# Biases and the attention residual summed in PSUM, the state carry as a slot of the scan, and new orders on all engines, in an eight-core transformer kernel

## The chip, the cores and the metric

The kernel runs on one Trainium2 chip, as one program on all 8 of its cores. No core talks to another: cores 2b and 2b+1 both work on sequence b of a batch of 4, do nearly all of the work twice, and each writes one half of the output rows. The metric is the time on the device of the slowest core, in microseconds (us), as a median over runs.

## The reference, cut to what matters

All tensors are fp32, the batch is 4, a sequence has S = 512 tokens of D = 128 features. An opening block, four layers of causal linear attention with an MLP, and a mixture of experts follow one another.

```python
h = layer_norm(hidden_states)                       # opening block
keys, values = h @ Wk.T + bk, h @ Wv.T + bv
w = exp((keys @ Wka.T + bka) / sqrt(128)); w = w / cumsum(w)
x1 = layer_norm(h_in + cumsum(w * keys) * values)   # then a +-1 weight ffn, residual, norm
for l in range(4):                                  # 16 heads of 8, chunks of the sequence
    q = elu(x @ Wq[l] + bq[l]) + 1
    k = elu(x @ Wk[l] + bk[l]) + 1
    v = x @ Wv[l] + bv[l]
    att = causal_linear_attention(q, k, v)          # sum_j<=i (q_i.k_j) v_j / (sum_j<=i q_i.k_j + 1e-6)
    x = ln(x + att @ Wo[l] + bo[l])
    x = ln(x + gelu(x @ W1[l] + b1[l]) @ W2[l] + b2[l])
x = ln(x)                                           # residual, norm, then 8 experts of 512
```

The feature map elu(z) + 1 is z + 1 for positive z and exp(z) otherwise, that is max(min(exp(z), 1), z + 1). The experts choose their 256 tokens each by the gate's softmax.

## The kernel before, in words

The sequence is cut into G = 2 groups of T = 256 tokens. One group in one layer is a unit; there are UNITS = 8 of them, u = 0 to 7, with layer u // 2 and group u % 2. Group 1 of a layer needs group 0's running sums, and a unit needs the output of the unit two before. There is no tile framework: every engine has its instructions in an order that is written out by hand, and waits on semaphores. The loop `for u in range(UNITS + 1)` of each engine runs the attention of unit u together with the MLP of unit u - 1, so each pass fills the waits of one with the work of the other.

A unit goes like this. `xT` holds the input with features on the partitions. PE projects keys, queries (both feature-major, 256 columns) and values (token-major). ACT takes exp(z + b) out of PSUM with the bias as a column, DVE takes the minimum with 1 (`k_min`, L985, `q_min`, L992) and then max(z + (b + 1), min) with the column `bias_one` (L987, L994). PE transposes the keys (`keys_to_tokens`), ACT copies them out (`keys_tm`), and PE makes the 8 chunk states as 32 x 32 products (`states`, L420). DVE masks them into `kv` (L1018), adds the last state of group 0 to the first column for group 1 (L1024), and scans them (`state`, L1027). DVE (three of four) and POOL (the last) spread the keys by head group into `keys_g` (L1006, L1293); ACT spreads the queries in four copies (L761); POOL and DVE spread the values in eight copies each (L285). PE multiplies the scores (L433, two halves), DVE masks them (`probs`, L1034). The denominators are a product of the queries and the running sum of keys (POOL, L1311), summed over heads by PE (L439) and inverted by ACT. `attend_before` (L452) and `attend_within` (L462) sum the result in PSUM, DVE divides (L1045), `output` (L471) projects it.

DVE then adds `res` (`y1`, L1051). `res` is the unit's input with tokens on the partitions plus the bias bo; POOL makes it (`block_residual` in layer 0, `residual2` later). Statistics (L878, L881), a reciprocal root on ACT (`rstd1`), normalising (L886). PE transposes (`norm1_to_features`, L480), ACT applies gamma and beta (`x1T`, L750), PE does `mlp_up` (L491), ACT the gelus (L766) with a table load before and after them, PE `mlp_down` (L501), DVE the second residual and norm, PE and ACT bring the result back to `xT` (`norm2_to_features`, L510, L786).

`keep_clock(n)` (L329) issues n matmuls of the identity whose result nobody reads. The order on PE in a middle unit is: keys, values and queries projected, 5 fillers, keys to tokens, norm1 to features of u - 1, states, mlp_up, scores first half, denominators, mlp_down, scores second half, attention, 1 filler, norm2 to features of u - 1, output. All loads are issued by SP at the start, in one fixed order; `ld_a` counts the first three of the layers' loads.

PSUM has 8 banks of 512 columns: bank 0 queries and denominators, 1 keys, 2 values, 3 and 4 the scores, 5 attention and its projection, 6 and 7 the MLP; the states use the upper halves of banks 1 to 4.

## Time and profile before

| | |
|---|---|
| median of 3 runs | 190.93 us (190.82 to 190.95) |
| profiled execution, its own time | 190.28 us |
| its span, slowest core (core 4) | 188.5 us; the cores from 185.6 to 188.5 |
| mean granted clock of core 4 | 0.946 of full speed |
| busy on core 4 | PE 166.9 us (89%), DVE 146.1 (78%), ACT 107.3 (57%), POOL 74.4 (39%) |
| chain that ended last | PE 50%, DVE 33%, ACT 7%, issue 3%, DMA 3% |

The span is the time from the first to the last instruction on a core; the execution's time is 1.8 us longer. Busy shares are means over stages with different limits. The opening block ends at about 28 us, the layers at about 150, the experts overlap and follow.

### The profile page before, as it was taken

How to read it: one execution, taken by the hardware profiler on the slowest of the kernel's cores; microseconds unless marked ns; L12 is line 12 of the kernel's file. 1: busy time of each engine (PE TensorE's matmuls, PEld its weight loads, DVE VectorE, ACT ScalarE, POOL GpSimd, SP SyncE). 2: the span in 40 equal slices, each digit the busy share in tenths (PEclk: the TensorE clock that was granted, in tenths of full speed). 3: DMA queues.
4: the chain of work that ended last, by engine and by line, in shares of the span. 5: the costliest groups of instructions: out<-in, count | busy, mean ns of one | idle time of the engine just before them, and what ended most of it. 6: DMA issues, size and time to landing. Idle time of an engine off the chain costs nothing.

```text
span 188.5 us, 6118 instructions; the slowest of 8 cores (185.6 to 188.5 us)
## 1 busy us (share of the span) xinstructions
PE 166.9 (89%) x2494; PEld 148.2 (79%) x2494; DVE 146.1 (78%) x458; ACT 107.3 (57%) x234; POOL 74.4 (39%) x169
## 2 busy tenths in 40 slices
PE   6486858699799899899899899899899999999992
PEld 6355538588798798798798798788788899999982
DVE  1388757989677987988988979979987373899954
ACT  3254343424954965956956956956936546552452
POOL 7960001751863813813814823833704334100020
PEclk9957558879999999999999999999999999999999
DMA  3999873995000000000000000000000000000000
GB/s 77 219 252 161 256 241 72 362 311 166 5 3 0 3 3 2 3 3 3 0 3 3 0 7 2 3 5 0 5 3 0 3 0 0 2 3 0 0 3 28
DMA packets 7852, 10.45 MB, mean 55 GB/s; under 512 B 1168, under 2 KB 4624, under 8 KB 7696
## 3 DMA queue, kind: packets, MB, share of 16 engines
q1 hardware_dynamic: 7824, 10.06, 19.9%
q8 instruction: 20, 0.33, 0.7%
q14 instruction: 8, 0.07, 0.1%
HBM read 9.93 MB, written 0.13 MB: 53 GB/s over the span
## 4 chain that ended last, share of the span: by engine, by line
PE 50%; DVE 33%; ACT 7%; issue 3%; DMA 3%; POOL 1%; SPq 1%; DVEq 0%; ACTq 0%
PE bank L433 8%; DVE keys_g L1006 7%; PE bank L501 7%; PE bank L550 6%; PE bank L543 5%; PE bank L452 4%; DMA x_in<-in_x 3%; PE bank L393 3%; PE bank L329 3%; PE bank L462 3%; DVE bn L878 3%; DVE k_sum L1012 2%; DVE z L886 2%; PE bank L403 2%; PE bank L439 2%
## 5 line engine op out<-in xcount | busy, mean ns | idle before, releaser
L329 PE MATMUL bank<-ident 128*128 128x128 f32 x172 | 26.8, 301 | 1.5 <-POOL ident L1244 1.5
L329 PEld LDWEIGHTS bank<-ident 128*128 128x128 f32 x172 | 24.5, 211 | 2.4 <-POOL ident L1244 1.5
L433 PEld LDWEIGHTS bank<-queries_j,keys_g 128*128 128x128 f32 x128 | 17.0, 205 | 6.3 <-DVE keys_g L1006 5.3
L433 PE MATMUL bank<-queries_j,keys_g 128*128 128x128 f32 x128 | 18.7, 293 | 3.6 <-DVE kv L1018 3.0
L285 POOL COPY values_g<-v_tm 32x64 f32<-32x64 f32 x64 | 17.4, 272 | 5.2 <-POOL qk_sum L1311 1.7
L664 ACT ACTIVATE lv<-mv,ln_eps 128x2 f32<-128x2 f32 (+1 forms) x24 | 7.1, 295 | 18.7 <-DVE mv L881 17.7
L1316 POOL TENSOR_TENSOR res<-z,rows_l 128x256 f32<-128x256 f32 x8 | 6.4, 802 | 28.3 <-DVE z L886 28.3
L851 ACT ACTIVATE hidden<-bank 128x512 f32<-128x512 f32 x16 | 9.5, 597 | 14.0 <-PE bank L543 14.0
L285 DVE COPY values_g<-v_tm 32x64 f32<-32x64 f32 x64 | 15.6, 244 | 2.0
L550 PE MATMUL bank<-we,hidden 128*128 128x128 f32 x128 | 17.1, 277 | 0.0
L543 PE MATMUL bank<-ownT,we 128*128 128x128 f32 x128 | 16.7, 276 | 0.0
L501 PEld LDWEIGHTS bank<-w,hidden 128*128 128x128 f32 x128 | 15.5, 192 | 0.9 <-ACT hidden L766 0.6
L501 PE MATMUL bank<-w,hidden 128*128 128x128 f32 x128 | 15.8, 276 | 0.2 <-ACT hidden L766 0.2
L491 PE MATMUL bank<-x1T,w 128*128 128x256 f32 x64 | 16.0, 392 | 0.0
L550 PEld LDWEIGHTS bank<-we,hidden 128*128 128x128 f32 x128 | 15.6, 192 | 0.0
L543 PEld LDWEIGHTS bank<-ownT,we 128*128 128x128 f32 x128 | 15.4, 192 | 0.0
L1006 DVE TENSOR_SCALAR keys_g<-kT,same_g 128x256 f32<-128x256 f32 x24 | 14.0, 637 | 0.0
L761 ACT ACTIVATE queries_j<-qT 32x256 f32<-32x256 f32 x32 | 13.1, 410 | 0.6
L491 PEld LDWEIGHTS bank<-x1T,w 128*128 128x128 f32 x64 | 11.5, 189 | 1.7 <-ACT x1T L750 0.2
L766 ACT ACTIVATE hidden<-bank,cols_l 128x256 f32<-128x256 f32 x32 | 12.7, 473 | 0.1
L1293 POOL TENSOR_SCALAR keys_g<-kT,same_g 128x256 f32<-128x256 f32 x8 | 4.0, 506 | 21.2 <-DVE kT L987 21.2
L1326 POOL TENSOR_TENSOR res<-z,rows_l 128x256 f32<-128x256 f32 x6 | 4.4, 726 | 19.3 <-DVE z L886 19.3
(190 smaller groups left out, 371.4 us busy)
## 6 DMA issues: line engine op xcount, KB each, us to landing
we<-in_we SPq DMA_DIRECT2D x1, 2048.0 KB, 13.8
rows_l<-in_rows_l SPq DMA_DIRECT2D x1, 1792.0 KB, 14.4
w<-in_w SPq DMA_DIRECT2D x1, 1024.0 KB, 17.7
w_qkv<-in_w_qkv SPq DMA_DIRECT2D x1, 768.0 KB, 7.5
x_in<-in_x SPq DMA_DIRECT2D x2, 128.0 KB, 4.1
w<-in_w SPq DMA_DIRECT2D x1, 256.0 KB, 5.9
w_o<-in_w_o SPq DMA_DIRECT2D x1, 256.0 KB, 15.3
rows<-in_rows SPq DMA_DIRECT2D x1, 192.0 KB, 12.6
```

The source lines that it names most:

```text
L285: return eng.tensor_copy(dst[:, :, r, :, g, :], src[:, :, :, g, :])
L329: pe.matmul(banks[bank][:, 0:128], ident[:, :], ident[:, :], start=True, stop=True)
L433: mm = pe.matmul(s_ps[i][:, k * 128:(k + 1) * 128], keys_g[:, u % 2, n, :, :], queries_j[:, u % 2, n, :, :], start=True, stop=True)
L452: pe.matmul(o_ps[q, n * C:(n + 1) * C], before, qT[q, u % 2, n * C:(n + 1) * C], start=(n == first), stop=False, skip_group_check=True)
L491: mm = pe.matmul(h_ps[f], w_1[:, layer(u), f * 128:(f + 1) * 128], x1T[:, u % 2], start=True, stop=True)
L501: mm = pe.matmul(y2_ps[:, t * 128:(t + 1) * 128], hidden[:, u % 2, f, t * 128:(t + 1) * 128], w_2[:, layer(u), f, :], start=(f == 0 and t ...
L543: mm = pe.matmul(u_ps[i % 3][:, f * 128:(f + 1) * 128], we_1[:, e, f * 128:(f + 1) * 128], ownT[:, g, :], start=True, stop=True)
L550: mm = pe.matmul(y_ps(i), h_e[:, i % 4, f * 128:(f + 1) * 128], we_2[:, i % E, f, :], start=(f == 0), stop=(f == NF - 1))
L761: act.activation(queries_j[q, u % 2, :, j, :], qT[q, u % 2].rearrange("p (n c) -> p n c", c=C), ACT.Copy).then_inc(s_qj, 1)
L766: act.activation(hidden[:, u % 2, f], h_ps[f], ACT.Gelu, bias=cols_l[:, layer(u), 6 + f:7 + f])\
L851: act.activation(h_e[:, i % 4, :], u_ps[i % 3][:, :], ACT.Gelu).then_inc(a_u, 1)
L1006: dve.tensor_scalar(keys_g[:, u % 2, :, g, :], kT[:, u % 2].rearrange("p (n c) -> p n c", c=C), same_g[:, g:g + 1], None, ALU.mult).then_i ...
```

## The change

The biases of q and k come as a one-row tensor `rows_qk`, to which DVE adds 1 once. For each unit PE first multiplies a row of it with a row of ones into the PSUM of keys and of queries (`bias_keys`, `bias_queries`) and adds the projection to that. PSUM then holds z + b + 1, ACT takes exp of it with the bias column -1, and DVE needs one operation in place of two: max(min(exp, 1), PSUM). The attention residual is summed on PE too (`residual1` on PE): a one-row matmul for bo and two matmuls of `xT` by the identity open the sum that `output` ends. `y1`, `res` of the layers below the last, `block_residual` and `residual2` on POOL are gone (DVE's `residual2` of the last layer stays); statistics and norm read PSUM. `kv` and `state` have 9 slots: slot 0 is zero in group 0 and a POOL copy of the last state in group 1, so the scan does the carry. PSUM banks are given anew and the orders of all engines change. Of the loads, one of 4 KB is put ahead of the layers'. POOL sets three more small constants. The five fillers behind the projections of the middle units become one. The core of the diff, with 8 columns of indentation taken off:

```diff
-s_ps = [banks[3], banks[4]]
-o_ps, wo_ps = banks[5][:, 0:T], banks[5][:, T:2 * T]
+s_ps = [banks[5], banks[3]]
+o_ps, wo_ps = banks[4][:, 0:T], banks[5][:, 0:T]
...
+    sp.dma_start(rows_qk[:, :, :, :], a["rows_qk"].unsqueeze(0)).then_inc(ld_b, 16)
...
+    def bias_keys(u):
+        if u == 0:
+            pe.wait_ge(v_one, 1)
+            pe.wait_ge(s_xT, 1)
+        else:
+            pe.wait_ge(s_ktm, u)
+        pe.matmul(k_ps, rows_qk[:, layer(u), 1, :], ones_row[:, :], start=True, stop=False)
     def project_keys(u):
         if u == 0:
             pe.wait_ge(ld_a, 48)
         pe.wait_ge(s_xT, u + 1)
-        if u:
-            pe.wait_ge(s_ktm, u)
-        pe.matmul(k_ps, w_qkv[:, layer(u), 1, :], xT[:, group(u)], start=True, stop=True).then_inc(pe_k, 1)
-    def project_queries(u):
+        pe.matmul(k_ps, w_qkv[:, layer(u), 1, :], xT[:, group(u)], start=False, stop=True).then_inc(pe_k, 1)
+    def bias_queries(u):
         if u:
             pe.wait_ge(s_q, u)
             pe.wait_ge(s_ld, u)
-        pe.matmul(q_ps, w_qkv[:, layer(u), 0, :], xT[:, group(u)], start=True, stop=True).then_inc(pe_q, 1)
+        pe.matmul(q_ps, rows_qk[:, layer(u), 0, :], ones_row[:, :], start=True, stop=False)
+    def project_queries(u):
+        pe.matmul(q_ps, w_qkv[:, layer(u), 0, :], xT[:, group(u)], start=False, stop=True).then_inc(pe_q, 1)
...
-        pe.wait_ge(s_kv, u + 1)
+        if i:
+            pe.wait_ge(s_kv, u + 1)
...
+    def residual1(u):
+        if u == 0:
+            pe.wait_ge(ld_r0, 16)
+        pe.wait_ge(s_p, 2 * u + 1)
+        row = rows_l[0:1, layer(u) - 1, 6, :] if layer(u) else rows0[0:1, 0, :]
+        pe.matmul(tiles(wo_ps), ones_row[:, 0:128], row.unsqueeze(1).broadcast_to([1, NT, 128]), start=True,
+                  stop=False, skip_group_check=True)
+        for t in range(NT):
+            pe.matmul(wo_ps[:, t * 128:(t + 1) * 128], xT[:, group(u), t * 128:(t + 1) * 128], ident[:, :],
+                      start=False, stop=False, skip_group_check=True)
     def output(u):
         if u == 0:
             pe.wait_ge(ld_o, 16)
         pe.wait_ge(s_att, u + 1)
         for t in range(NT):
             mm = pe.matmul(wo_ps[:, t * 128:(t + 1) * 128], attT[:, t * 128:(t + 1) * 128],
-                           w_o[:, layer(u), :], start=True, stop=True)
+                           w_o[:, layer(u), :], start=False, stop=True, skip_group_check=True)
...
-    pe.wait_ge(c_zero, 4)
+    pe.wait_ge(c_zero, 5)
+    bias_keys(0)
+    bias_queries(0)
     for u in range(UNITS + 1):
-        if u < UNITS:
-            if u != 1:
-                project_keys(u)
-            project_values(u)
-            if u != 1:
-                project_queries(u)
-                keep_clock(5)
         if u == 0:
+            project_keys(0)
+            project_values(0)
+            project_queries(0)
+            keep_clock(5, 5)
             ffn_to_tokens(1)
-        if u < UNITS:
-            keys_to_tokens(u)
-        if u == 1:
+            keys_to_tokens(0)
+            states(0)
+            keep_clock(4, 5)
+            norm_to_features(5, 2).then_inc(p_x2, 1)
+            scores(0, 0)
+            denominators(0)
+            scores(0, 1)
+            bias_keys(1)
+            bias_queries(1)
+            project_keys(1)
+            attend_before(0)
+            attend_within(0)
+            project_queries(1)
+            residual1(0)
+            output(0)
+            project_values(1)
+            keys_to_tokens(1)
             keep_clock(8)
+            continue
+        if 1 < u < UNITS:
+            project_keys(u)
+            project_queries(u)
+            keep_clock(1)
         if u == UNITS:
             keep_clock(12)
-        if u:
-            norm1_to_features(u - 1)
-        if 1 <= u < UNITS:
-            states(u)
+        norm1_to_features(u - 1)
+        if 1 < u < UNITS:
+            project_values(u)
+            keys_to_tokens(u)
         if u == UNITS:
             keep_clock(3)
-        if u == 0:
+        mlp_up(u - 1, (0, 1))
+        if u < UNITS:
             states(u)
-            keep_clock(4, 5)
-            norm_to_features(5, 2).then_inc(p_x2, 1)
-            keep_clock(0)
-        if u:
-            mlp_up(u - 1, (0, 1))
-            mlp_up(u - 1, (2, 3))
+        mlp_up(u - 1, (2, 3))
         if u < UNITS:
             scores(u, 0)
+            scores(u, 1)
+        mlp_down(u - 1, (0, 1))
+        if u == UNITS:
+            own_to_features(0)
+        mlp_down(u - 1, (2, 3))
+        if u < UNITS:
             denominators(u)
-        if u:
-            mlp_down(u - 1, (0, 1))
-            if u == UNITS:
-                own_to_features(0)
-            mlp_down(u - 1, (2, 3))
-        if u < UNITS:
-            scores(u, 1)
-            if u == 0:
-                project_keys(1)
             attend_before(u)
             attend_within(u)
-            if u == 0:
-                project_queries(1)
-            keep_clock(1)
-        if u and u - 1 < UNITS - G:
+            residual1(u)
+            output(u)
+        if u - 1 < UNITS - G:
             norm2_to_features(u - 1)
-        if u < UNITS:
-            output(u)
+        if u < UNITS - 1:
+            bias_keys(u + 1)
+            bias_queries(u + 1)
...
-        act.activation(k_exp[:, :], k_ps, ACT.Exp, bias=cols_l[:, layer(u), 1:2]).then_inc(s_ke, 1)
+        act.activation(k_exp[:, :], k_ps, ACT.Exp, bias=minus_one[:, 0:1]).then_inc(s_ke, 1)
...
-    act.wait_ge(c_zero, 4)
+    act.wait_ge(c_zero, 5)
     for u in range(UNITS + 1):
-        if u < UNITS and u != 1:
-            exp_keys(u)
         if u:
             rstd1(u - 1)
         if u < UNITS and u != 1:
+            exp_keys(u)
             exp_queries(u)
         if u == UNITS:
             rstd(mv0[:, 0, :, 1], lv0[:, 0], rs0[:, 0], f_mv, NT, f_lv, f_rs, 1)
         if u == 1:
             for j in range(4):
                 spread_queries(u, j)
-        if u < UNITS:
+            keys_to_tokens(u)
+        if u:
+            norm1_to_features(u - 1)
+        if u < UNITS and u != 1:
             keys_to_tokens(u)
         if u == 0:
             rstd0(5)
-        if u:
-            norm1_to_features(u - 1)
...
+    dve.wait_ge(ld_b, 16)
+    dve.tensor_scalar(rows_qk[:, :, :, :], rows_qk[:, :, :, :], 1.0, None, ALU.add).then_inc(v_one, 1)
...
-        dve.tensor_scalar(k_min[:, :], k_exp[:, :], 1.0, None, ALU.min).then_inc(s_km, 1)
-        dve.wait_ge(s_km, u + 1)
-        dve.scalar_tensor_tensor(out=kT[:, u % 2], in0=k_ps, scalar=bias_one[:, layer(u), 1:2],
-                                 in1=k_min[:, :], op0=ALU.add, op1=ALU.max).then_inc(s_k, 1)
+        dve.scalar_tensor_tensor(out=kT[:, u % 2], in0=k_exp[:, :], scalar=1.0, in1=k_ps, op0=ALU.min,
+                                 op1=ALU.max).then_inc(s_k, 1)
...
-        dve.tensor_tensor(kv[:, p].rearrange("p c (t r) -> p c t r", t=NT),
+        dve.tensor_tensor(kv[:, p, :, 1:].rearrange("p c (t r) -> p c t r", t=NT),
...
-            dve.tensor_tensor(kv[:, p, :, 0:1], kv[:, p, :, 0:1], state[:, 1 - p, :, NC - 1:NC], ALU.add)\
-                .then_inc(s_kc, 1)
...
-    def residual_sum1(u):
+    def stats1(u):
         p = u % 2
         dve.wait_ge(pe_wo, u + 1)
-        dve.wait_ge(s_res, u + 1)
-        dve.tensor_tensor(y1[:, p], tiles(wo_ps), res[:, group(u)], ALU.add).then_inc(s_y1, 1)
-        dve.wait_ge(s_y1, u + 1)
-        stats(y1[:, p], bn1[:, p], mv1[:, p], s_bn1, s_mv1, u + 1)
+        stats(tiles(wo_ps), bn1[:, p], mv1[:, p], s_bn1, s_mv1, u + 1)
     def norm1(u):
         p = u % 2
-        normalise(z1[:, p], y1[:, p], mv1[:, p], rs1[:, p], s_rs1, s_z1, u + 1)
+        normalise(z1[:, p], tiles(wo_ps), mv1[:, p], rs1[:, p], s_rs1, s_z1, u + 1)
...
-    dve.wait_ge(c_zero, 4)
-    for u in range(UNITS + 1):
-        if u:
-            residual_sum1(u - 1)
+    dve.wait_ge(c_zero, 5)
+    bias_values(0)
+    keys_map(0)
+    queries_map(0)
+    residual0(5)
+    sum_keys(0)
+    spread_keys(0)
+    norm0(5)
+    prefix_states(0)
+    spread_last_values(0)
+    mask_scores(0, 0)
+    mask_scores(0, 1)
+    keys_map(1)
+    divide(0)
+    spread_keys(1)
+    queries_map(1)
+    for u in range(1, UNITS + 1):
+        stats1(u - 1)
         if u == UNITS:
             final_sum(0)
-        if u < UNITS:
-            bias_values(u)
-            if u != 1:
-                keys_map(u)
-        if u:
-            norm1(u - 1)
+        norm1(u - 1)
         if u == UNITS:
             final_norm(0)
-        if u < UNITS and u != 1:
-            queries_map(u)
-        if u == 0:
-            residual0(5)
         if u < UNITS:
+            if u > 1:
+                keys_map(u)
+                queries_map(u)
+            bias_values(u)
+            if u > 1:
+                spread_keys(u)
             sum_keys(u)
-            if u != 1:
-                spread_keys(u)
-        if u == 0:
-            norm0(5)
-        if u < UNITS:
             prefix_states(u)
             spread_last_values(u)
             mask_scores(u, 0)
-        if u:
-            residual_sum2(u - 1)
-        if u < UNITS:
             mask_scores(u, 1)
-        if u and u - 1 < UNITS - G:
-            norm2(u - 1)
-        if u and u - 1 >= UNITS - G:
-            residual2(u - 1)
-        if u == 0:
-            keys_map(1)
+        residual_sum2(u - 1)
         if u < UNITS:
             divide(u)
-        if u == 0:
-            spread_keys(1)
-            queries_map(1)
+        if u - 1 < UNITS - G:
+            norm2(u - 1)
+        else:
+            residual2(u - 1)
...
+    def carry_states(u):
+        pool.wait_ge(s_st, u)
+        pool.tensor_copy(kv[:, 1, :, 0:1], state[:, 0, :, NC:NC + 1]).then_inc(s_kc, 1)
...
     for u in range(UNITS):
+        if group(u):
+            carry_states(u)
         if u == 1:
             spread_last_keys(u)
         if u:
             residual1(u - 1)
         if u != 1:
             spread_last_keys(u)
-        weigh_key_sums(u)
         spread_first_values(u)
         pool.wait_ge(s_vg, 8 * (u + 1))
+        weigh_key_sums(u)
+        pool.wait_ge(s_vg, 8 * (u + 1))
+        if u == 0:
+            pool.wait_ge(ld_a, 48)
+            pool.wait_ge(ld_r0, 16)
         if u < G:
-            block_residual(u)
+            pool.wait_ge(d_z, NT * (2 * G + u + 1))
             pool.tensor_tensor(x2b[:, u], x2[:, u], over_tiles(rows0[:, 2, :]), ALU.add).then_inc(s_x2b, 1)
             sum_rows(u)
         if u == UNITS - 2:
...
             for h in range(HALVES):
                 pool.tensor_scalar(own_ident[:, h, :], ident[:, :], half_col[:, h:h + 1], 1.0, ALU.mult,
                                    ALU.mult).then_inc(g_sel, 1)
-        if u and u - 1 < UNITS - G:
-            residual2(u - 1)
```

## Rows read from the trace of the kernel before

**Rows 1.** The clock line of the page, 40 slices of the span in order

```profile
PEclk9957558879999999999999999999999999999999
```

**Rows 2.** The chain of waits, first and last of six alike: start, length, piece

```profile
62.12 1.89 DVE keys_g L1006 x3
...
131.33 1.89 DVE keys_g L1006 x3
```

**Rows 3.** Timeline of PE in one unit: start, length, instruction, count, idle before

```profile
73.13 1.28 PE L329 MATMUL bank<-ident 128*128 128x128 f32 x10
...
75.10 0.75 PE L420 MATMUL bank<-v_tm,keys_tm 32*32 32x32 f32 x64 [0.16 <-ACT keys_tm L755]
75.78 1.99 PE L491 MATMUL bank<-x1T,w 128*128 128x256 f32 x8
78.30 1.13 PE L433 MATMUL bank<-queries_j,keys_g 128*128 128x128 f32 x8 [0.52 <-DVE kv L1018]
79.26 0.60 PE L439 MATMUL bank<-qk_sum,same_head 128*128 128x256 f32 x2
79.70 1.95 PE L501 MATMUL bank<-w,hidden 128*128 128x128 f32 x16
...
84.28 0.49 PE L329 MATMUL bank<-ident 128*128 128x128 f32 x2
...
84.87 0.71 PE L471 MATMUL bank<-w_o,attT 128*128 128x128 f32 x4
85.64 0.70 PE L393 MATMUL bank<-xT,w_qkv 128*128 128x256 f32 x2
```

**Rows 4.** Timeline of DVE in the same unit

```profile
73.24 0.28 DVE L985 TENSOR_SCALAR k_min<-k_exp 128x256 f32<-128x256 f32 x1
...
75.85 1.97 DVE L1006 TENSOR_SCALAR keys_g<-kT,same_g 128x256 f32<-128x256 f32 x3
...
78.18 0.29 DVE L1024 TENSOR_TENSOR kv<-kv,state 128x32 f32<-128x32 f32 x1
...
79.27 1.87 DVE L285 COPY values_g<-v_tm 32x64 f32<-32x64 f32 x8
...
84.39 0.42 DVE L1045 TENSOR_TENSOR attT<-bank,inv_T 128x256 f32<-128x256 f32 x1 [0.26 <-PE bank L462]
85.62 0.42 DVE L1051 TENSOR_TENSOR y<-bank,res 128x256 f32<-128x256 f32 x1 [0.80 <-PE bank L471]
86.08 0.49 DVE L878 BATCH_NORM_STATS2 bn<-y 128x6 f32<-128x128 f32 x2
```

**Rows 5.** Timeline of ACT in the same unit

```profile
75.44 1.71 ACT L761 ACTIVATE queries_j<-qT 32x256 f32<-32x256 f32 x4
...
78.46 1.57 ACT L766 ACTIVATE hidden<-bank,cols_l 128x256 f32<-128x256 f32 x4
...
85.03 0.56 ACT L786 ACTIVATE xT<-bank,cols_l 128x256 f32<-128x256 f32 x1 [1.53 <-PE bank L510]
```

**Rows 6.** Timeline of PE in units 0 and 1

```profile
27.88 1.06 PE L393 MATMUL bank<-xT,w_qkv 128*128 128x256 f32 x2
28.74 1.06 PE L403 MATMUL bank<-w_qkv,xT 128*128 128x128 f32 x4
...
42.38 0.70 PE L399 MATMUL bank<-xT,w_qkv 128*128 128x256 f32 x2
...
48.15 0.75 PE L420 MATMUL bank<-v_tm,keys_tm 32*32 32x32 f32 x64 [1.06 <-ACT keys_tm L755]
```

**Rows 7.** Timeline of DVE in the opening block and in unit 0

```profile
11.27 0.93 DVE L957 TENSOR_SCALAR w_sign<-w_sign 128x128 f32<-128x128 f32 x1
...
36.26 3.68 DVE L285 COPY values_g<-v_tm 32x64 f32<-32x64 f32 x8
```

**Rows 8.** Timeline of POOL in the opening block and in the middle unit

```profile
11.11 1.02 POOL L1274 MEMSET values_g<- 128x1024 f32 x1
...
76.91 0.75 POOL L1311 TENSOR_TENSOR qk_sum<-qT,k_sum 128x256 f32<-128x256 f32 x1
```

71 lines of the change are left out of this document (25 added, 46 removed).

## The prediction

> **What bounds the kernel now.** I read the clock line of the page first: the reader is to see that after about 42 us the granted TensorE clock is at its full level and stays there, and that it dips only in the opening [rows 1]. Then the chain of waits: it runs through unit after unit (one unit is one group of 256 tokens in one layer), and the same piece comes back six times in the middle of the kernel, from 62.12 to 131.33 us, so a unit lasts 69.21/5 = 13.84 us [rows 2]. Units 2 to 7 have this form; six such periods lie between the attention of unit 1 and that of unit 7. Last the timelines of the four engines inside one unit, where the reader is to see which wait ends last.
>
> PE's unit [rows 3]: a 256-column matmul costs 0.44 us (79.26 to 79.70), a 128-column one 0.22 (five fillers from 73.13 at 10 records, two records each, are 1.11). Its waits are few: about 0.4 before the states at 75.10, 0.74 before the scores (four 0.44 matmuls from 75.78 end at 77.56, the scores start at 78.30), 0.3 before the next key projection, and some 0.3 in small gaps. So of 13.84 us about 12.0 are work, 1.1 of it fillers. DVE idles only about 1 us a unit, behind the attention and behind the output projection [rows 4]. ACT has slack in sum, but its run spread_queries 1.71, table load, first gelu lies on the way to the second half of the MLP [rows 5]. Two engines that are both nearly full: removing work from one helps only if the other follows.
>
> **The change part by part.**
>
> *PE, added per unit:* two one-row bias matmuls of 256 columns and, in the residual, one one-row matmul of 256 columns and two full 128-column ones. At the column price that is 3 x 0.44 + 2 x 0.22 = 1.76 us. *Removed:* the five fillers behind the projections, 1.11. PE's work becomes 12.0 - 1.1 + 1.75 = 12.65. No row shows a one-row matmul. Nearest from above is the 256-column matmul at 0.44; from below the 32 x 32 states, 32 of which end in 0.68 us (75.10 to 75.78), 0.66 ns a column, so 0.17 us for 256 [rows 3]. I take 0.44, since these still stream 256 columns into all 128 output rows. With 0.17 a unit would be 0.8 shorter, as far as DVE allows.
> By the Trainium skill (TensorE: Matmul & The Clock Gate, Why this matters for your kernels) a matmul with few contraction rows takes the time of a full one. By it the three cost 1.32 us a unit, by the 32 x 32 row 0.5; no row here has the one-row case.
>
> *DVE, removed per unit:* k_min and q_min (0.3 each with their hand-over), the residual sum (0.45), every second unit the carry into kv (0.3) [rows 4]. Statistics and normalisation now read PSUM; the last operands of this size read from either memory within a tenth of a microsecond, so 0 to +0.2. The scan is an eighth longer, +0.1. Net 1.0 us less, from 12.8 to about 11.8.
>
> *POOL, removed:* residual2 (two adds) and block_residual; added a 32-column copy of the carry. Off the path.
>
> *The order.* I walk a unit from t = 0, the end of attend_within (84.28 in the trace), with durations and hand-overs of the rows.
> PE: 0.10 to change from small tiles, residual 0.88, so output starts at 0.98; the division (starts at +0.11, next matmul 0.48 later [rows 3, 4]) is ready at 0.59 and hidden under the residual. In the old order the output started at +0.59: the residual costs 0.39 of path here. Output ends 1.42, norm2_to_features 1.64, two biases 2.52. xT starts 0.20 after the transposes and PE follows 0.61 behind its start (85.03 to 85.64 [rows 3, 5]), so 2.45: the biases just fill this wait. Projections end 3.40, filler 3.62.
> DVE: reads the output 0.75 after its start (84.87 to 85.62), so at 1.73, without the 0.45 of the sum; statistics 0.70 (from 86.08), rstd on ACT 0.60, norm1 at 3.03 to 3.64. norm1_to_features 3.62 to 3.84, x1T 4.04 to 4.60 (0.56, the length of the xT row), and mlp_up starts at 4.65, with 0.1 of exposed weight load 4.75. In between PE has values and key transposes, so it waits only about 0.15 + 0.1.
> From there everything up to the end of attend_within is the same set of work as before between 75.10 and 84.28, 9.18 - 0.74 = 8.44 us with its small gaps; the wait of 0.74 on the keys and kv is gone, as DVE has spread the keys by 6.8 and both parts of the scores come after 7.2. So the period is 4.75 + 8.44 = 13.2.
> Check of the others: the spread queries start at 5.0, the first gelu comes 3.0 later (75.44 to 78.46 [rows 5]) at 8.0, PE reaches mlp_down at 9.0 and needs two gelus (0.9): no slack there, no wait either. DVE runs in order from norm1 to the second statistics, 3.03 to 12.9, before the division at 13.3: 0.3 of slack, and its own loop (norm1 to division 9.8, then 0.48 + 0.75 + 0.70 + 0.60 back to norm1) is 12.4. What is late next is therefore PE itself.
> Six periods: 6 x (13.84 - 13.2) = 3.8 us won.
>
> *The opening loses.* (1) The +1 on the 1 x 1024 bias rows sits in DVE's queue between the two sign operations. There a 128-element operation takes 0.93 us while POOL clears buffers of 1 us each [rows 7, 8]; DVE's next scan waited only 0.34 behind. The new one takes 0.6 to 1.1, so +0.5 on a path that DVE holds until 28 us. Its DMA, issued fifth with 4 KB, is hidden: the operation runs 8 us later. (2) bias_keys(0) and bias_queries(0) stand behind the block's matmul and ahead of the first projection, on which everything waits; at the lower clock one projection is 0.86 (27.88 to 28.74 [rows 6]), so 1.7 for the two; about 0.9 is left once the following projections fall into the full clock (rows 1 dip to 5 there), and DVE's missing k_min and q_min take 0.5 of it back: +0.4. (3) bias_keys(1) and bias_queries(1) come ahead of unit 0's attention: +0.88. That ends at 42.38 now [rows 6] and at 44.1 after. (4) Then query projection 0.44, residual 0.88, output 0.44 (45.9); statistics from 46.15, norm1 47.45; ACT spreads unit 1's queries after that rstd, 47.2 to 48.95, keys_tm 0.4, x1T 0.56: mlp_up at 50.05. Then 8.44 to 58.5. Before, states start at 48.15 [rows 6] and the same work ends at 56.57. So the opening costs +1.9, bounds +0.9 (clock and first biases hidden) and +3.
>
> *The tail* is unchanged within 0.1: the residual hides the division, the sum is gone.
>
> Sum: -3.8 + 1.9 = -1.9. The profiled execution took 190.28 (span 188.5 and 1.8 around), giving 188.4; the median of the three runs is 0.65 above it, so I give 188.9 to be compared with 190.93.
>
> **The rivals.**
> *A, PE cheaper or opening kinder:* one-row matmuls nearer 0.17, or an opening of +0.9. DVE's loop then holds the unit at about 12.7 to 13.0: -4 to -6 + 1.9, about 187.4. For it: PE's small tiles are that cheap. Against: columns set the price in all wide rows. 0.2.
> *B, the gain is given back at the gelus:* ACT's run from the spread queries to the gelus has no slack, so each tenth by which kT, keys_tm or x1T comes late moves mlp_down. With 0.3 per unit the period is 13.5, and 6 x 0.34 = 2.0 is the opening's loss: 190.9, no change. For it: ACT carries x1T ahead of keys_tm now; against: the three pieces fit in the walk. 0.12.
> *C, the shared port, slower:* POOL's weigh_key_sums goes behind its value copies and so falls on DVE's eight value copies. In unit 0 these took 3.68 us while POOL ran adds of 0.75 [rows 7, 8], in the unit shown 1.87. If each unit pays 1.8, DVE's loop is 12.4 + 1.8 = 14.2: 6 x 0.36 + 1.9 = +4.1, so 195. It decides from 1.2 us of extra DVE time per unit (12.4 + 1.2 = 13.6, where the six periods only pay the opening). For it: unit 0. Against: only one 0.75 us operation (76.91 [rows 8]) falls there, so 0.6, which the slack takes. 0.1.
> The Trainium skill (SBUF — State Buffer, Who interferes with whom) says that VectorE copies in a two-port mode and GpSimd operations lock each other out for a whole instruction; unit 0's 0.46 against 0.23 us per copy agrees with it.
> *D, the opening costs more than the units give:* the lower clock of 28 to 30 and 36 to 40 us lasts longer, since the biases and the order shift what PE does there. Up to +4 in place of +1.9 gives 191.5 to 192. 0.1.
> My own case has 0.48 with 188.0 to 189.9.
>
> **Numbers.** About 0.2% (0.4 us) can be told from no change. Faster: own case 0.48, A 0.2 and the better part of B: 0.70. Same 0.12. Slower C, D: 0.18. The range goes from A's middle, 187.2, to the lower end of D, 191.5; C is left out.
>
> **What would show it.** Right: a period of 13.1 to 13.3 between PE's attentions; the one-row matmuls starting 0.44 apart; PE waiting under 0.3 before mlp_up and nothing ahead of the scores; unit 1's attention ending near 58.5; DVE idle rising above 1.5 us a unit. Wrong: periods above 13.5 with PE waiting on gelu or on x1T (B), value copies over 0.3 us each (C), a clock under full after 44 us (D), biases 0.2 apart (A).

## The result and the profile after

The changed kernel is slower, by a ratio of 1.0275 with a 95% interval of 1.0251 to 1.03: 195.95 and 196.37 us against 190.92 (190.82 to 190.95) of the kernel before on the same chip. Two further executions of it, 225 and 227 us, were disturbed and are left out. The forecast was 188.9 us, in a range of 187.2 to 191.5. The profiled execution took 195.95 us, its slowest cores (2 and 4) 194.2.

First the clock line and the busy line of the page, to be held against [rows 1] and the table of before (PE 166.9, DVE 146.1):

```profile
PE 175.9 (91%) x2510; PEld 151.1 (78%) x2510; DVE 137.3 (71%) x430; ACT 107.8 (56%) x234; POOL 67.4 (35%) x162
PEclk9996556969999999999999999999999999999978
```

DVE has 9 us less to do and PE 9 us more. The clock line dips in slices 4 to 7 (15 to 34 us) and again in slice 9; a slice of 4.9 us is too coarse to say more. To place the difference I cut each core's trace at marks that both kernels have (medians over the eight cores of the profiled execution, us; the end of attend_within is read as the start of the matmul behind it):

| | block's last matmul L354 starts | unit 0, from there to the end of its attend_within | unit 1 | six periods to the end of unit 7's attention | tail |
|---|---|---|---|---|---|
| before | 25.44 | 15.17 | 14.19 | 83.12 | 48.89 |
| after | 24.59 | 21.63 | 15.09 | 82.79 | 49.06 |

So two things are to be explained: unit 0 lost 6.5 us where the whole opening was to cost 1.9, and the six periods won 0.3 us where 3.8 were forecast (13.80 a period, 13.2 in the forecast). Unit 1 lost 0.9; its attention ends at 61.7 us on core 4, where 58.5 was forecast.

**The middle units.** PE's timeline on core 4, from the residual on to the second half of the MLP (start, length, instruction; it answers to [rows 3], where the pieces from 84.28 on are the same stretch). Here and below, a row's length overlaps the next one, so the price of a pair is the distance between two starts.

```profile
61.68 0.69 PE L478 MATMUL bank<-rows,ones_row 1*128 1x256 f32 x2
62.30 0.71 PE L481 MATMUL bank<-ident,xT 128*128 128x128 f32 x4
62.85 0.61 PE L489 MATMUL bank<-w_o,attT 128*128 128x128 f32 x4
63.30 0.38 PE L528 MATMUL bank<-ident,z 128*128 128x128 f32 x2
63.61 0.69 PE L393 MATMUL bank<-ones_row,rows_qk 1*128 1x256 f32 x2
64.14 0.59 PE L405 MATMUL bank<-ones_row,rows_qk 1*128 1x256 f32 x2
64.66 0.70 PE L399 MATMUL bank<-xT,w_qkv 128*128 128x256 f32 x2
65.20 0.59 PE L408 MATMUL bank<-xT,w_qkv 128*128 128x256 f32 x2
...
66.52 0.38 PE L318 MATMUL bank<-ident,kT 128*128 128x128 f32 x2
66.89 1.13 PE L509 MATMUL bank<-x1T,w 128*128 128x256 f32 x4
...
75.39 0.69 PE L478 MATMUL bank<-rows_l,ones_row 1*128 1x256 f32 x2
```

PE waits for nothing here, and mlp_up runs straight into the transposes: the waits are gone as forecast. But from the residual's start to mlp_up it takes 5.21 us where the walk had 4.65, since the next start comes 0.52 to 0.62 behind a one-row matmul and 0.54 to 0.55 behind the full ones that follow, where 0.44 was taken. Behind mlp_up 8.50 us follow (66.89 to 75.39), as forecast (8.44 and the 0.10 of the change from small tiles).

**The opening.** PE's granted clock in windows of 2 us on core 4 (window, PE busy with its instructions, granted clock, DMA share, GB/s), with the two stretches that matter:

```profile
26.00:28.00 2.00, 2.00 (x5) 0.50 0.52 142
28.00:30.00 2.00, 2.00 (x8) 0.50 0.91 253
30.00:32.00 2.00, 2.00 (x10) 0.50 1.01 384
32.00:34.00 2.00, 1.53 (x25) 0.72 1.05 268
...
36.00:38.00 2.00, 0.00 (x0) 1.00 0.94 296
38.00:40.00 2.00, 1.21 (x9) 0.99 1.05 348
40.00:42.00 2.00, 2.00 (x10) 0.50 0.70 235
42.00:44.00 2.00, 2.00 (x10) 0.66 0.03 11
```

0.50 is the level of 1.2 GHz, 1.00 that of 2.4 GHz. Before, all eight cores had 1.00 from 30 to 32 us. After, they have 0.70, 0.83, 0.50, 0.50, 0.50, 0.50, 0.55 and 0.50, with PE busy all the time. Windows of a quarter of a microsecond, set against each core's own start of unit 0, say the same without the scatter of the start: before, the clock rises 2.0 to 3.3 us behind the block's last matmul, after 6.1 to 8.6. PE's timeline of the same core says what it was busy with:

```profile
25.71 1.21 PE L393 MATMUL bank<-ones_row,rows_qk 1*128 1x256 f32 x2
26.72 1.05 PE L405 MATMUL bank<-ones_row,rows_qk 1*128 1x256 f32 x2
27.70 1.22 PE L399 MATMUL bank<-xT,w_qkv 128*128 128x256 f32 x2
...
30.42 2.34 PE L329 MATMUL bank<-ident 128*128 128x128 f32 x10
...
38.23 0.44 PE L318 MATMUL bank<-ident,x 128*128 128x128 f32 x2 [2.47 <-DVE x L913]
39.23 1.39 PE L443 MATMUL bank<-queries_j,keys_g 128*128 128x128 f32 x8 [0.56 <-ACT xT L737]
...
53.08 1.10 PE L509 MATMUL bank<-x1T,w 128*128 128x256 f32 x4 [1.41 <-ACT x1T L777]
```

Two biases, 2.0 us, stand where the kernel before starts its projections [rows 6]; everything behind them up to the fillers stays at the low level (five fillers 2.1 us, 1.1 at full clock [rows 3]). Then PE waits 2.47 us for a norm on DVE. The clock falls again, from 39.8 to 43.4 us, but that alone is not new: before, it fell at this point on six of the eight cores (on core 4 from 36.5 to 39.9 us), after on all eight. Why PE waits longer for the norm stands in the timelines of DVE and of POOL:

```profile
8.69 1.51 DVE L984 TENSOR_SCALAR rows_qk<-rows_qk 1x1024 f32<-1x1024 f32 x1
...
34.89 1.83 DVE L1028 TENSOR_SCALAR keys_g<-kT,same_g 128x256 f32<-128x256 f32 x3
36.63 1.54 DVE L913 TENSOR_SCALAR x<-y_b,mv,rs 128x128 f32<-128x128 f32 x2
```

```profile
35.79 0.77 POOL L1372 TENSOR_TENSOR x2b<-x,rows 128x256 f32<-128x256 f32 x1
36.53 1.30 POOL L1301 TENSOR_TENSOR shift<-rows_l 128x512 f32<-128x512 f32 x1
```

And the same place in the kernel before (DVE, PE, POOL):

```profile
34.58 0.59 DVE L886 TENSOR_SCALAR x<-y_b,mv,rs 128x128 f32<-128x128 f32 x2
35.22 0.44 PE L318 MATMUL bank<-ident,x 128*128 128x128 f32 x2 [1.11 <-DVE x L886]
37.95 0.72 POOL L1359 TENSOR_TENSOR x2b<-x,rows 128x256 f32<-128x256 f32 x1
```

Before, POOL's two adds came behind that norm and fell on DVE's value copies (3.68 us [rows 7], now 1.71). With block_residual gone and qk_sum moved they run during the norm, which takes 1.54 us where it took 0.59. DVE loses no more to POOL than it did; the loss now lies on the way to PE. So there were three suspects: the one-row matmuls themselves (their price, and what they do to the clock), their place ahead of unit 0's projections, and POOL's adds.

### The profile page after: what moved, and what is told of

It reads as the page before. It is cut to its first block, busy times and chain, and to the rows that moved or that the text cites. A ratio compares the mean times of both kernels' runs of the same rounds, so it can differ in the third digit from the quotient of the medians.

```text
span 194.2 us, 6079 instructions; the slowest of 8 cores (192.4 to 194.2 us)
## 1 busy us (share of the span) xinstructions
PE 175.9 (91%) x2510; PEld 151.1 (78%) x2510; DVE 137.3 (71%) x430; ACT 107.8 (56%) x234; POOL 67.4 (35%) x162
## 4 chain that ended last, share of the span: by engine, by line
PE 76%; DVE 11%; ACT 5%; DMA 2%; issue 1%; POOL 1%; SPq 1%
PE bank L443 8%; PE bank L509 8%; PE bank L519 8%; PE bank L566 7%; PE bank L559 5%; PE bank L459 4%; PE bank L329 3%; PE bank L399 3%; PE bank L469 3%; PE bank L393 3%; PE bank L481 3%; PE bank L478 3%; PE bank L429 2%; DVE bn L905 2%; DMA x_in<-in_x 2%; PE bank L408 2%
## 5 line engine op out<-in xcount | busy, mean ns | idle before, releaser
L1333 POOL TENSOR_TENSOR res<-z,rows_l 128x256 f32<-128x256 f32 x8 | 5.9, 732 | 56.2 <-DVE z L913 56.2
L284 POOL COPY values_g<-v_tm 32x64 f32<-32x64 f32 x64 | 19.9, 311 | 4.5 <-POOL res L1337 0.2
L329 PE MATMUL bank<-ident 128*128 128x128 f32 x108 | 18.3, 318 | 1.8 <-POOL ident L1263 1.8
L329 PEld LDWEIGHTS bank<-ident 128*128 128x128 f32 x108 | 17.2, 230 | 2.4 <-POOL ident L1263 1.8
L509 PE MATMUL bank<-x1T,w 128*128 128x256 f32 x64 | 17.8, 403 | 1.4 <-ACT x1T L777 1.4
L284 DVE COPY values_g<-v_tm 32x64 f32<-32x64 f32 x64 | 17.1, 268 | 2.0
L566 PE MATMUL bank<-we,hidden 128*128 128x128 f32 x128 | 18.0, 286 | 0.0
L443 PE MATMUL bank<-queries_j,keys_g 128*128 128x128 f32 x128 | 17.0, 288 | 0.6 <-ACT xT L737 0.6
L559 PE MATMUL bank<-ownT,we 128*128 128x128 f32 x128 | 16.7, 276 | 0.0
L566 PEld LDWEIGHTS bank<-we,hidden 128*128 128x128 f32 x128 | 16.4, 200 | 0.0
L1055 DVE TENSOR_TENSOR probs<-bank,causal 128x512 f32<-128x512 f32 x16 | 10.4, 687 | 1.8 <-PE bank L443 1.5
```

Of the source, the lines that this page charges most:

```text
L284: return eng.tensor_copy(dst[:, :, r, :, g, :], src[:, :, :, g, :])
L329: pe.matmul(banks[bank][:, 0:128], ident[:, :], ident[:, :], start=True, stop=True)
L443: mm = pe.matmul(s_ps[i][:, k * 128:(k + 1) * 128], keys_g[:, u % 2, n, :, :], queries_j[:, u % 2, n, :, :], start=True, stop=True)
L509: mm = pe.matmul(h_ps[f], w_1[:, layer(u), f * 128:(f + 1) * 128], x1T[:, u % 2], start=True, stop=True)
L559: mm = pe.matmul(u_ps[i % 3][:, f * 128:(f + 1) * 128], we_1[:, e, f * 128:(f + 1) * 128], ownT[:, g, :], start=True, stop=True)
L566: mm = pe.matmul(y_ps(i), h_e[:, i % 4, f * 128:(f + 1) * 128], we_2[:, i % E, f, :], start=(f == 0), stop=(f == NF - 1))
```

## The experiments

All segments below are medians over the cores of the profiled execution, cut as above.

**1. All one-row matmuls made full.** The products keep their value: rows 1 to 127 of rows_qk are zero, and the residual's row, which lies in all 128 partitions, is multiplied by a tile of 1/128.

```diff
-rows_qk = sb("rows_qk", [1, L, 2, 128]);  ones_row = sb("ones_row", [1, T])
+rows_qk = sb("rows_qk", [128, L, 2, 128]);  ones_row = sb("ones_row", [128, T])
+mean_w = sb("mean_w", [128, 128])                        # POOL: memset to 1/128
+dve.memset(rows_qk[:, :, :, :], 0.0).then_inc(v_zq, 1)   # first on DVE; SP waits for it
-dve.tensor_scalar(rows_qk[:, :, :, :], ...)
+dve.tensor_scalar(rows_qk[0:1, :, :, :], ...)
-pe.matmul(tiles(wo_ps), ones_row[:, 0:128], row of partition 0, ...)
+pe.matmul(tiles(wo_ps), mean_w[:, :], row of all 128 partitions, ...)
```

> The changed kernel with every one-row matmul made a 128-row one of the same result: the bias rows are zero-padded to 128 partitions and multiplied with a tile of ones, the residual's bias row is multiplied, from its 128 copies, with a tile of 1/128. Column counts, order and waits stay. Theory 1 (one-row matmuls leave the granted clock at its lower level in unit 0, and each change between a one-row and a full matmul costs PE 0.1 to 0.2 us): the stretch from the first projection to the end of unit 0's attention falls from 20.4 us to about 16 to 17, the six middle periods fall from 82.8 to about 80 us, the whole is 188 to 190. Rival (the columns and the new order alone set the time, whatever the rows): both stretches stay within 0.3 us, the whole stays near 196.

Measured: 192.3 us, 1.0064 (1.0043 to 1.0085) of before. Unit 0 took 18.98 us (21.63 after), unit 1 14.70 (15.09), the six periods 79.86 (82.79), so 13.31 each. Three quarters of the loss is gone without one matmul fewer. The period is now near the forecast one (13.2). The gain was overrated: 188 to 190 us were expected, and unit 0 counted from its first bias takes about 18 us where 16 to 17 were.

**2. Only unit 0's two biases full.** The slice of both operands is 128 rows for u == 0 and one row for the other units.

> The changed kernel with only the two bias matmuls of unit 0 made 128-row ones (zero-padded), all others stay one-row. Theory 1, clock half alone: unit 0's stretch falls as in the run with all rows full, 20.4 to about 16 to 17 us, while the six middle periods stay at 82.8; the whole is about 192. Rival (the clock is late for another reason, such as PE reaching its run of matmuls earlier): unit 0 stays near 20.

Measured: unit 0 18.50 us, unit 1 15.09, six periods 82.78. The two effects come apart: the opening's 3.1 us, at the median of the cores, belong to two matmuls alone, the 2.9 of the periods to the others. Its granted clock from 30 to 32 us was 1.00 on seven cores and 0.92 on the eighth. The time itself was 198.54 us (197.14 to 200.52), where about 192 were expected, and no better than the changed kernel: cores 1, 3 and 4 were at 0.50 again from 40 to 42 us and ended last; core 1, at 195.4 us, stayed there from 36 to 52. What the segments gain at the median, the slowest core need not show.

**3 and 4. On the kernel before, two more matmuls ahead of the first projection,** one-row in one kernel, full in the other, into a bank that nobody reads. Nothing else differs from before.

```diff
 def project_keys(u):
+    if u == 0:
+        pe.wait_ge(s_xT, 1)
+        for _ in range(2):
+            pe.matmul(banks[4][:, 0:T], ident[0:1, :], xT[0:1, 0], start=True, stop=True)   # one row
+            # or, in the other kernel:  ident[:, :], xT[:, 0]
```

> The kernel before with two matmuls of one row and 256 columns added ahead of unit 0's first projection, into a bank nobody reads. Theory 1: the clock stays low over these and the following projections and fillers, so unit 0's stretch grows from 14.2 by 3 us or more. Rival (only their columns count): two times 0.86 us at the lower clock at most, of which the clock's rise gives back a part, so +0.9 to +1.7 us.

> The kernel before with two matmuls of 128 rows and 256 columns added at the same place, same bank. Theory 1: the clock rises as it did before, at about 29 to 30 us, so unit 0's stretch grows by 0.9 to 1.7 us, less than with one-row matmuls by 1.5 us or more. Rival: the same as the one-row run within 0.3 us.

Measured: 195.25 us, 1.0214 (1.0173 to 1.0256), with one row; 192.22 us, 1.0062 (1.0032 to 1.0093), with 128. Unit 0 takes 17.72 and 16.63 us, against 15.17. With one row that is +2.55, between the 3 of the theory and the 1.7 of its rival; with full rows +1.46 is within the range expected, but the two are 1.1 apart and not 1.5. Same place, same number of columns, and 3.0 us apart in time: 1.1 of it lies in unit 0, 0.8 ahead of the edit in the two profiled executions (the block's last matmul starts at 26.44 and 25.67), and the two slowest cores of the one-row kernel, 1 and 2, take 16.05 us for unit 1 where the others take 14.37. PE's timeline of core 4, on which the block's last matmul starts at the same time in both (25.36 and 25.37), first with one row:

```profile
26.48 2.07 PE L582 MATMUL bank<-xT,ident 1*128 1x256 f32 x4
28.48 1.22 PE L393 MATMUL bank<-xT,w_qkv 128*128 128x256 f32 x2
...
31.20 1.52 PE L329 MATMUL bank<-ident 128*128 128x128 f32 x10
```

```profile
26.36 1.91 PE L582 MATMUL bank<-xT,ident 128*128 128x256 f32 x4
28.06 1.06 PE L393 MATMUL bank<-xT,w_qkv 128*128 128x256 f32 x2
...
30.62 1.28 PE L329 MATMUL bank<-ident 128*128 128x128 f32 x10
```

The pair itself takes 2.00 us with one row and 1.70 with 128, start to start, and the clock, low in both over the first projection, rises at about 31.6 us in the one and 30.6 in the other. The same on every core, as the time from the start of the block's last matmul to the rise of the clock (all eight cores, us):

| ahead of unit 0's first projection | kernels | clock rises after |
|---|---|---|
| nothing | before | 2.0 to 3.3 |
| two full matmuls | runs 1, 2, 4, 6 and 9 | 2.0 to 5.2 |
| two one-row matmuls | after, runs 3 and 5 | 6.0 to 8.9 |
| one-row matmuls, but not in this place | run 11 | 2.0 to 4.3 |

No core of the third line comes near one of the others, whatever the time at which it starts. Even the full pair costs 1.46 us in unit 0, more than the 0.4 of the forecast's step.

**5. POOL's adds moved, in the changed kernel.** x2b of both groups and the first sum_rows go behind spread_last_keys(1), ahead of residual1(0); the second sum_rows goes to u == 4.

```diff
+if u == 1:                       # behind spread_last_keys(1)
+    sum_rows(0)
+    for g in range(G):
+        pool.tensor_tensor(x2b[:, g], x2[:, g], over_tiles(rows0[:, 2, :]), ALU.add).then_inc(s_x2b, 1)
+if u == 4:
+    sum_rows(1)
-if u < G:
-    ... x2b of group u, sum_rows(u)
```

> The changed kernel with POOL's opening sums moved: the sum of the second residual's rows for the opening (x2b, both groups) and the first sum of rows go from the ends of units 0 and 1 to POOL's idle time ahead of unit 1's residual, the other sum of rows to unit 4. Theory 2 (in the changed kernel these adds fall on DVE's norm of the block's second half, which took 1.5 us for two 0.3 us operations because it is locked out while POOL works): unit 0's stretch falls by about 0.9 us, to 19.5, and the whole to about 195. Rival (that norm is not on the path, PE's low clock is): no change beyond 0.3 us.

Measured: 201.01 us, 1.0466 (1.041 to 1.0522), where 195 were expected: worse by itself. Unit 0 is 2.1 us shorter (19.50, as expected), the norm takes 0.59 again on the slowest core, but unit 1 is 1.9 longer (17.02). The windows of core 4, the slowest, show where, and the next rows (POOL, then DVE) that the adds have only found another victim:

```profile
44.00:46.00 2.00, 2.00 (x5) 0.50 0.03 9
...
50.00:52.00 2.00, 2.00 (x7) 0.50 0.00 0
```

```profile
48.42 1.27 POOL L1301 TENSOR_TENSOR shift<-rows_l 128x512 f32<-128x512 f32 x1
...
49.35 1.94 DVE L1028 TENSOR_SCALAR keys_g<-kT,same_g 128x256 f32<-128x256 f32 x3
```

keys_g of unit 1 took 0.87 us before (42.83) and takes 1.94 here. The two engines do hold each other up, by about as much as the norm showed; the low clock in unit 1 outweighs it. On core 4 it lasts from 38 to 55 us.

**6. Full rows, without the filler of the middle units** (`keep_clock(1)` left out).

> The kernel with all rows full, and without the one filler (0.22 us) behind the projections of the middle units. If PE's own work bounds a unit (the forecast's account), each of the six periods loses 0.22 us and the six fall from 79.9 to about 78.6. Rival: ACT bounds that part, since the key and query exps run one after the other and the copy of x1T, on which mlp_up waits, comes behind them; then PE only waits longer there and the six stay at 79.9 within 0.2.

Measured: 191.68 us, 1.005 (1.0009 to 1.0091), not to be told from run 1. The six periods take 79.74 us, 0.12 less where six fillers of 0.22 are 1.3. DVE's normalisation of the next attention output says why; the rows of run 1 and then of this run, whose residuals start at 73.62 and 74.45:

```profile
76.56 0.73 DVE L918 TENSOR_SCALAR z<-bank,mv,rs 128x128 f32<-128x128 f32 x2 [0.60 <-ACT rs L698]
```

```profile
77.39 0.73 DVE L917 TENSOR_SCALAR z<-bank,mv,rs 128x128 f32<-128x128 f32 x2 [0.60 <-ACT rs L697]
```

It starts 2.94 us behind the residual in both, and mlp_up 4.71 in both. The stretch is set by output, statistics, reciprocal root and norm; PE's work only fits into it, as the rival had said, which put it down to ACT. That is as the walk had it (norm at 2.93, mlp_up at 4.65 from the residual). In the kernel after, the one-row price delays the output by 0.19 (61.68 to 62.85, against 0.98 with full rows) and the norm with it (64.81, at 3.13); the other 0.3 comes behind. No run takes that part apart; the likely reason is that the longer biases no longer fit into the wait.

**7. The biases of unit 0 out of the way, with full rows.** The keys' bias goes ahead of the block's last waits, the queries' bias behind its projection, and the fillers behind ffn_to_tokens(1).

```diff
+# behind ffn_to_tokens(0):
+pe.matmul(k_ps, rows_qk[:, 0, 1, :], ones_row[:, :], start=True, stop=False)
-bias_keys(0); bias_queries(0)
 project_keys(0); project_values(0)
-project_queries(0)
-keep_clock(5, 5); ffn_to_tokens(1)
+pe.matmul(q_ps, w_qkv[:, 0, 0, :], xT[:, 0], start=True, stop=False)
+pe.matmul(q_ps, rows_qk[:, 0, 0, :], ones_row[:, :], start=False, stop=True).then_inc(pe_q, 1)
+ffn_to_tokens(1); keep_clock(5, 5)
```

> The kernel with all rows full, and with unit 0's biases out of the way of its projections: the keys' bias goes into PE's idle time ahead of the block's last transposes, the queries' bias is added behind the query projection, and the transposes of the block's ffn go ahead of the five fillers. Theory (the two bias matmuls ahead of the first projection cost their 1.7 us at the lower clock in full, as DVE has nothing to do meanwhile): the stretch from the first projection to unit 0's attention falls from 17.9, measured from the bias, to about 15.8 to 16.3; the whole falls by 1.5 to 2 us, to 190.5. Rival (the norm of the block's second half, late by the POOL adds, sets the pace): it falls by less than 0.7.

Measured: 190.88 us, 0.9943 (0.99 to 0.9985). Unit 0 takes 16.76 us, 2.2 less than in run 1; the rest is unchanged (14.70, 79.88). The interval ends just below 1: this kernel is faster than the one before, by about half a per cent. Three edits are in this run, so the 2.2 us belong to them together.

**8. All together:** runs 1, 5 and 7, and in unit 1 ACT copies keys and x1T out before it spreads the queries.

> All rows full, unit 0's biases out of the way, POOL's opening sums later, and in unit 1 ACT copies keys_tm and x1T ahead of spreading the queries, so that mlp_up does not wait for the four spreads (it waited 1.4 us). If the losses of the opening are these and add up: unit 0 loses 1.7 + 0.9, unit 1 0.8 us of the kernel with all rows full (192.3), giving about 188.9, faster than the kernel before by 1%. Rival (they hide one another): above 190.5, no faster than before.

Measured: 187.1 us (186.41 to 190.19), 0.977 (0.9736 to 0.9804): faster than both kernels, and faster than the 188.9 expected. Unit 0 takes 14.81 us, unit 1 14.79, the six periods 79.80. The windows of its slowest core; the kernel after had 0.50 from 30 to 32 and from 40 to 42 us:

```profile
30.00:32.00 2.00, 1.93 (x16) 1.00 0.12 27
...
38.00:40.00 2.00, 2.00 (x41) 1.00 1.02 372
40.00:42.00 2.00, 2.00 (x107) 1.00 1.04 385
```

From 30 us to the end of unit 0 all eight cores are at 1.00: the second fall of the clock, which the kernel before has on six cores and the kernel after on all, does not come. And its PE timeline in a middle unit, the answer to the one of after:

```profile
96.00 0.70 PE L486 MATMUL bank<-rows_l,mean_w 128*128 128x256 f32 x2
96.53 0.61 PE L489 MATMUL bank<-ident,xT 128*128 128x128 f32 x4
96.98 0.61 PE L497 MATMUL bank<-w_o,attT 128*128 128x128 f32 x4
97.42 0.38 PE L536 MATMUL bank<-ident,z 128*128 128x128 f32 x2
97.64 0.60 PE L400 MATMUL bank<-ones_row,rows_qk 128*128 128x256 f32 x2
98.08 0.59 PE L413 MATMUL bank<-ones_row,rows_qk 128*128 128x256 f32 x2
98.51 0.65 PE L406 MATMUL bank<-xT,w_qkv 128*128 128x256 f32 x2
99.00 0.59 PE L416 MATMUL bank<-xT,w_qkv 128*128 128x256 f32 x2
...
100.70 0.48 PE L517 MATMUL bank<-x1T,w 128*128 128x256 f32 x1
```

Residual to mlp_up is 4.70 us against 5.21, start to start: 0.53 and 0.45 where one row had 0.62 and 0.55, and 0.22, 0.44, 0.43, 0.49 where it had 0.31, 0.53, 0.52, 0.54. So each of the three one-row matmuls lasts 0.09 longer to the next start than the full one in its place, the start ahead of the biases comes 0.09 later, and the full matmuls behind lose 0.10 and 0.05: 0.51 in all. Half of it lies where the shape changes; the 0.09 between the two biases does not.

**9. Runs 1 and 5 alone,** full rows and POOL's adds moved, the biases of unit 0 in their old place.

> The kernel with all rows full, and with nothing else than POOL's opening sums later. The first try of this move, on one-row matmuls, shortened unit 0 but met 16 us of low clock; with full rows the clock should be up. If the adds lock DVE's norm out, the stretch from the block's ffn matmul to the end of unit 0's attention falls from 18.98 us by about 0.9 to 18.1 and that norm takes 0.6 in place of 1.5 us; unit 1 and the six periods stay. Rival (POOL is not the cause): within 0.3.

Measured: 193.09 us, 1.0078 (1.003 to 1.0126), like run 1. Unit 0 wins 1.5 us (17.47; 0.9 was expected), unit 1, which was to stay, loses 2.3 (17.01). On cores 1 and 2, whose clock is full through unit 1, it takes 15.65, 0.95 more than in run 1, with keys_g at 2.32 us for 0.87; the rest is the clock, which falls on the others at 49 to 52 us. Run 8 has the same adds on the same keys_g and takes 14.79: ACT's new order, which starts the spread queries behind x1T, is the only edit in its unit 1 that run 9 lacks, and it seems to give that 0.9 back.

**10. Run 8 without the middle filler.**

> The kernel with all changes together (187.1), and without the filler of the middle units. The run without it on the slower version took 0.1 us from the six periods in place of 1.3. Expected the same: 186.9 to 187.2. If PE's work bounds, 185.8.

Measured: 187.89 us, 0.9784 (0.9723 to 0.9845), six periods 79.74. No difference in the periods, as in run 6; the whole is slightly above the 186.9 to 187.2 expected, not below.

**11. Run 8 with one-row matmuls.**

> The kernel with all changes together (187.1), but with one-row matmuls again in place of the full ones, order and waits kept. Theory 1: the six periods return from 79.8 to 82.8 us by the changes of shape on PE, and the opening loses the clock for longer, 1 to 3 us; the whole is 191 to 193. Rival (the opening's order alone was the trouble, and the periods gain by something else that came with the full rows): the opening stays, the whole is 187 to 189.

Measured: 192.58 us, 1.0039 (1.0 to 1.0079). The six periods go back to 82.81 us, 3.0 more than in run 8, and unit 0 takes 15.43, only 0.6 more where 1 to 3 were expected. So one-row matmuls by themselves don't spoil the opening: those of unit 0 that stand right in front of the first projection, at the point where the clock is about to rise, do. 187.1 against 192.6 is the shape of the operands alone, as nothing else differs; the medians of unit 0 and of the periods hold 3.6 us of these 5.5. Of the rest the profiled executions show a start 0.8 later and, on the two slowest cores, 1 and 6, one period of 15.2 us at a clock that had fallen.

## Why the prediction was wrong, by its own steps

*The walk of a unit: right in form, one term mis-sized.* The period was 13.80 us where 13.2 was forecast. The wait ahead of the scores is gone, PE waits for nothing before mlp_up, DVE is idle 2.55 us a unit (11.16 busy of the 13.71 between two residuals, "above 1.5" was asked; the 1.0 us less was rather more), the remaining set is 8.50 us, B's wait at the gelus did not come. With full operands the walk's 13.2 measured 13.31. The term that failed is "I take 0.44" for a one-row matmul: 0.52 to 0.62, 0.09 more than a full one in the same place, with as much again on its neighbours, 0.5 us a unit, 2.9 in six. The argument for 0.44 counted columns, and looked for the rows that resemble the matmul itself. It did not ask what a different shape costs in a stream of full ones, though the same walk put 0.10 on the change from small tiles (which is why the full residual in run 8 has 0.53). The Trainium skill (TensorEngine Tiling (Array Packing), Key Properties) says that changing the tiling mode, unlike changing the tile, drains TensorE. If a one-row matmul runs in such a mode, the 0.09 us at each of the three changes agree with it; the 0.09 between two one-row matmuls and the 0.10 and 0.05 between full ones behind them lie at no change, and no run shows the mode itself. The rule of the Trainium skill weighed in the prediction (TensorE: Matmul & The Clock Gate, Why this matters for your kernels), a short contraction takes a full one's time, agrees with the rows' own lengths (0.59 us for the second bias in either shape, 64.14 and 98.08). The distances between starts, 0.52 against 0.43, do not agree with it, and they set the time.

*Opening, step 1, the +1 on the bias rows: within the scatter on most cores.* The operation took 1.51 us, not 0.6 to 1.1, yet the block's last matmul starts 0.85 us earlier at the median. On core 4 x_in landed earlier in this execution, so this says that the term is within the scatter of the first load, no more. On core 5 the operation took 2.44 us, and DVE's scan behind it started 4.96 us behind the statistics where it had been 3.51: there the step lost about 1.4.

*Opening, step 2, the biases ahead of the first projection: the step that failed most.* It took them for 1.7 us at the low clock and booked 0.4, since the following projections would "fall into the full clock". They do not: the one-row pair pushes the high level behind them, from 2.0 to 3.3 us behind the block's last matmul to 6.1 to 8.6. Nor do the missing k_min and q_min give 0.5 back, as DVE waits 1.63 us for PE there (before its sum at 33.23). Four runs show the loss: 3.1 us in unit 0 between one-row and full operands for these two matmuls alone (run 2), +2.55 and +1.46 us for such a pair on the kernel before (runs 3 and 4), and 2.2 us won by taking the full pair away from there (run 7, together with the fillers' new place). The rival's price and the step's were both read at the wrong thing, the matmuls' own length, and not at the length of the low stretch behind them. Rival D had the mechanism, at 0.1 and "up to +4 in place of +1.9"; the start, unit 0 and unit 1 together lost 6.5. Its sign, a clock under full after 44 us, did not come: on all cores the low stretches are over by then. Rival C's 195 is near the time measured, by luck: the copies that were to cost it are not what cost it here.

*Opening, not in the forecast: POOL's adds.* block_residual was struck from POOL as "Off the path". That it kept x2b and sum_rows behind DVE's norm was missed: they now meet it, 1.54 us for 0.59, the three keys_g ahead of it 1.83 for 1.33, and PE waits 2.47 us where it waited 1.11. With the biases still in place, moving the adds gave 1.5 us (run 9) and 2.1 (run 5) in unit 0, and lost 2.3 and 1.9 in unit 1. Runs 7 and 8 differ in unit 0 by the adds alone, and the cores of run 7 say how the 2.0 us between them come about: on five cores the norm takes 1.50 to 1.54 us, PE waits 1.0 to 1.7, the clock falls, and unit 0 takes 16.7 to 18.0 us; on cores 2, 6 and 7 the norm takes 1.11, PE waits 0.6, the clock stays, and unit 0 takes 14.4 to 14.6, as short as in run 8. Rival C looked for this lock at the value copies, where it is small: 2.22 us in the unit at 70.04 for 1.87 [rows 4]. By the Trainium skill (SBUF — State Buffer, Who interferes with whom) VectorE and GpSimd can hold a shared port against each other for a whole instruction; the norm here and the 1.94 for 0.87 us of keys_g in run 5 agree.

*Opening, steps 3 and 4, unit 1.* The two biases of step 3 took 1.16 us for 0.88 (43.11 to 44.27 on core 4), the one-row term once more. For unit 1 the forecast was 14.4 us from attention to attention (44.1 to 58.5), the measured time 15.09. With full operands it is 14.70, so 0.4 of the 0.7 missed is the one-row price again. The wait of 1.41 us on x1T, behind four spread queries on ACT, was in the walk (mlp_up 5.95 behind attention), and ends 0.5 later than that (46.59 to 53.08 on core 4). Taking it apart (run 8) left unit 1 at 14.79, no shorter than the 14.70 of run 1, but with POOL's adds in it, which alone made it 15.65 (run 9, cores 1 and 2).

*Tail:* 0.17 us longer at the median (49.06 for 48.89), where at most 0.1 was forecast. The forecast's own sum is off by 0.1 too: 190.93 less 1.9 is 189.0, not 188.9. Neither matters here.

*What stays open.* Moving POOL's adds without moving the biases lets the clock fall in unit 1 on most cores (runs 5 and 9), and it falls there on one or two cores of runs 1, 2, 3 and 6 as well, but on none of run 8. Whether PE's waits there or the time at which a core arrives decide it, no run takes apart. The same holds for the second fall in unit 0, on six cores before, on none in run 3 and on three in run 4. Nor is it shown why one-row matmuls hold the clock down, or why they are 0.09 us longer beside each other.

## What to carry to other kernels

Moving an add onto PE as a one-row matmul is cheap in columns only: read from the starts, not from the lengths, what another operand shape costs in a stream, and if it costs, pad the contraction to the neighbours' rows with zeros or a tile of 1/128. What is put ahead of the first dense stretch of PE can cost more than its own length: what counts is when the clock reaches its high level, so bound such an edit by the length of the low stretch behind it. And an operation struck from an engine that "has slack" also moves all its later ones forward; look up what they will then run beside.

## What the runs showed of the hardware that was not expected

One-row matmuls ahead of a dense stretch keep TensorE at the low level where full ones of the same columns let it rise: in two kernels that differ in nothing else, the clock rose 6.1 to 8.6 us behind the block's last matmul with two one-row matmuls and 2.1 to 5.2 with two full ones (runs 3 and 4, all cores). At 2.4 GHz, from a one-row matmul of 256 columns to the next start it takes 0.52 to 0.62 us, 0.09 more than from a full one in the same place (0.43 to 0.53), and the full ones that follow lose up to 0.1 as well. And a DVE operation on a single partition of 1024 elements took 1.51 us, on one core 2.44, with POOL clearing buffers beside it, longer than three of 128 partitions by 256 elements (1.09 at 67.06).
